# Per-head attend with stacked hi and lo parts, and 32 softmax scalings moved to ScalarE, in a fused chain of four cross-attention layers

## The chip, the cores and the metric

One Trainium2 chip; all 8 cores run the same program, each on one batch element, with no exchange between them. The metric is the device time of the slowest core in microseconds (us). One execution was taken with the profiler; its trace is of core 6.

## What is computed

Four cross-attention layers follow each other on x (112 rows, 256 columns) with one context (375 rows, 512 columns). Layers 0, 1 and 3 ("large") have 16 heads of width 64:

```
q = x @ Wq;  k = ctx @ Wk;  v = ctx @ Wv          # Wq 256x1024, Wk and Wv 512x1024
probs = softmax(q k^T / 8 + col_bias)             # per head, 112 x 375
out   = concat_heads(probs v) @ Wo + bo + x
```

The column bias lowers four chosen context columns by a mask. Layer 2 is smaller: an RMS norm, 16 query heads of width 16 that share 4 key and value heads, no bias. All is float32.

## The kernel before

**Precision.** TensorE multiplies in a faster float32 format with fewer bits. A factor is therefore split in two: ScalarE rounds it (`copy`, line 542, the "hi" part) and VectorE or GpSimd subtracts that from the original (`low`, lines 663 and 839, the "lo" part). A product is three passes, hi by hi, hi by lo and lo by hi (`three`, line 359).

**A pair of heads n** (0 to 31, eight per layer) goes through steps: `scores` (two banks, one a head); `maximum` (VectorE, line 722: adds the bias and takes the row's extreme, 112x375 a head); `exp` (ScalarE, line 585, with the row sum); `normalise` (VectorE, line 728 the reciprocal of the sum, line 732 the scaling of the probabilities; in layers 1 and 2 GpSimd scales head 1, line 860); `transpose` (TensorE, line 478, three chunks of 125 context rows a head); `probs_hi` and `probs_lo` (ScalarE and VectorE split the transposed probabilities into pT); `attend` (TensorE); `attended` (ScalarE copies head 0 of the result into oT, VectorE head 1, line 746); `output` (TensorE, line 520, one matmul into a running sum over the layer's pairs). `result` (line 754) adds the base and gives the next layer's x, which `turn` transposes.

**Attend before.** The stationary operand is the values of two heads side by side (125x128), the moving one the probabilities of both heads (125x224), in three chunks and three passes: 9 matmuls into one bank. Half of the product is not used: head 0's rows of head 1's columns, and the reverse. Layer 2's attend has a hi and lo stack of values in the stationary operand already, and takes 6 matmuls.

```
last = three(dst, lambda a, t: v[a][:, u % RING, t, p * P:(p + 1) * P], weights, TCH)
```

**Fill.** The projections of context to keys (`keys`, 12 matmuls of 376 columns) and values (`values`, 12 of 256) for 12 units of two pairs each don't depend on x. They are placed between the steps by the table FILL. Their results leave two alternating banks through a hi copy on ScalarE and a lo subtraction on VectorE; a third piece waits for the first to be out. Their raw weights are loaded by SyncE's queue and split by ScalarE (hi, 1.0 us each) and GpSimd (lo, four pieces).

**Order.** `order()` writes one list of steps by hand, and every engine goes through it in this order with its own part of each step. `LAGS` says how many pairs later the transposes and the attend come: in layer 0 transpose(n-1) and attend(n-1) follow scores(n), in the others attend(n-2). `normalise(n)` and `exp(n)` come on their engines after the step that follows scores(n). `output` of a pair follows the attend of the next pair, and at the end of a layer its own. An engine that waits holds up all behind it. The waits that matter: attend(n) waits until pT of n is split (`dve_t`) and, as there is one bank for it, until oT of pair n-1 is copied (`act_o`, `dve_o`); output(n) waits for oT of n; `attended` waits for the attend and for the output of two pairs before.

## Time and profile before

| | us |
|---|---|
| median of 3 runs | 230.29 (230.22 to 230.86) |
| the profiled execution, its own time | 230.1 |
| its span on the slowest core, first to last instruction | 228.2 |
| spans of the 8 cores | 226.6 to 228.2 |
| mean granted TensorE clock | 1.0 of full speed on every core (0.998 on one) |

The span is what the engines' rows divide up; 1.9 us lie around it. A row of a group gives the line, engine, operation and tiles, the shapes of output and input, the count, the busy time with the mean of one instruction in ns, and the idle time of the engine ahead of them with what ended it. PE is TensorE, DVE VectorE, ACT ScalarE, POOL GpSimd. The mean of a matmul is its latency: neighbours overlap, so a series is measured by the chain's pieces.

### The profile page before, as it was taken

To read this page: it belongs to the slowest core of one execution; us is meant where nothing else is said; L and a number is where in the kernel's file an instruction comes from. 1 tells how busy PE (TensorE), PEld (TensorE's weight loads), DVE (VectorE), ACT (ScalarE), POOL (GpSimd) and SP (SyncE) were. 2 spreads that over 40 slices of the span, in tenths; PEclk is the share of its full clock that TensorE was granted. 3 is DMA by queue.
4 is the path that set the end of the run, shared out by engine and by line. 5 is a ranking of instruction groups with operands and counts; after the bars stand their busy time and mean duration, and the time that the engine had idled before them with its cause. 6 is when DMAs were issued, how large, how long until landed. Compare 5 with 4: busy or idle time off the path is not lost.

```text
span 228.2 us, 4435 instructions; the slowest of 8 cores (226.6 to 228.2 us)
## 1 busy us (share of the span) xinstructions
PE 217.3 (95%) x1542; PEld 193.8 (85%) x1542; DVE 157.0 (69%) x460; ACT 128.2 (56%) x336; POOL 83.7 (37%) x117
## 2 busy tenths in 40 slices
PE   5499999999999999999999999999999899999994
PEld 5358999899988999899988898888987799888892
DVE  0455578975798545858669874588988258778981
ACT  2144478655667433578557457279676327455650
POOL 1032726952376040229957360026862600000000
DMA  5899879972202571003632203000000000000000
GB/s 117 253 326 294 269 206 288 319 285 96 92 10 85 207 264 80 4 0 95 177 100 95 92 0 95 1 0 3 0 0 1 3 0 4 0 0 3 0 3 20
DMA packets 8293, 22.18 MB, mean 97 GB/s; under 512 B 880, under 2 KB 3808, under 8 KB 7888
## 3 DMA queue, kind: packets, MB, share of 16 engines
q1 hardware_dynamic: 8272, 21.90, 30.8%
q8 instruction: 13, 0.21, 0.4%
q14 instruction: 8, 0.07, 0.1%
HBM read 21.78 MB, written 0.11 MB: 96 GB/s over the span
## 4 chain that ended last, share of the span: by engine, by line
PE 87%; DVE 4%; DMA 3%; issue 2%; ACT 2%; SPq 1%; POOL 1%; DVEq 0%; ACTq 0%
PE bank L359 53%; PE bank L478 10%; PE bank L463 7%; PE bank L520 5%; PE bank L402 4%; DMA wk_raw<-in_wk 3%; PE bank L369 3%; PE bank L495 2%; PE bank L456 1%; DVE pT_lo L663 1%; PE bank L427 1%; POOL probs L860 1%; ACT pT_hi L542 1%; ACT probs L585 1%; ACT v_hi L542 1%
## 5 line engine op out<-in xcount | busy, mean ns | idle before, releaser
L839 POOL TENSOR_TENSOR wv_lo<-wv_raw,wv_hi 128x256 fp32r<-128x256 f32 (+1 forms) x46 | 34.3, 778 | 31.6 <-ACT wv_hi L542 31.6
L359 PE MATMUL bank<-wv_hi,ctxT_hi 128*125 128x256 f32 (+1 forms) x144 | 43.3, 301 | 0.1
L839 POOL TENSOR_TENSOR wk_lo<-wk_raw,wk_hi 128x256 fp32r<-128x256 f32 (+1 forms) x45 | 33.6, 776 | 24.1 <-ACT wk_hi L542 24.1
L359 PE MATMUL bank<-wv_hi,ctxT_lo 128*125 128x256 f32 (+1 forms) x144 | 40.8, 283 | 0.0
L359 PE MATMUL bank<-wv_lo,ctxT_hi 128*125 128x256 f32 (+1 forms) x144 | 40.7, 283 | 0.0
L585 ACT ACTIVATE probs<-probs,neg_max 112x375 f32<-112x375 f32 x64 | 38.2, 605 | 0.0
L542 ACT ACTIVATE pT_hi<-bank 125x336 fp32r<-125x336 f32 x64 | 25.5, 446 | 16.3 <-PE bank L478 16.2
L359 PE MATMUL bank<-ctxT_hi,wk_hi 128*128 128x376 f32 x92 | 32.6, 355 | 0.0
L663 DVE TENSOR_TENSOR pT_lo<-bank,pT_hi 125x336 fp32r<-125x336 f32 x64 | 29.6, 502 | 3.7 <-ACT pT_hi L542 3.5
L359 PE MATMUL bank<-ctxT_lo,wk_hi 128*128 128x376 f32 x92 | 30.8, 335 | 0.0
L359 PE MATMUL bank<-ctxT_hi,wk_lo 128*128 128x376 f32 x92 | 30.7, 333 | 0.0
L478 PEld LDWEIGHTS bank<-ident,probs 112*125 112x125 f32 x192 | 24.2, 188 | 7.4 <-issue 5.1
L478 PE MATMUL bank<-ident,probs 112*125 112x112 f32 x192 | 29.2, 285 | 0.9 <-POOL probs L860 0.8
L663 DVE TENSOR_TENSOR kT_lo<-bank,kT_hi 128x376 fp32r<-128x376 f32 x24 | 13.2, 548 | 22.6 <-ACT kT_hi L542 22.5
L359 PEld LDWEIGHTS bank<-wv_hi,ctxT_hi 128*125 128x125 f32 x144 | 26.8, 186 | 2.1 <-issue 1.5
L860 POOL TENSOR_TENSOR probs<-probs,row_inv 112x375 f32<-112x375 f32 x16 | 13.0, 811 | 41.9 <-DVE row_inv L728 41.9
L542 ACT ACTIVATE kT_hi<-bank 128x376 fp32r<-128x376 f32 x24 | 11.6, 483 | 27.6 <-PE bank L359 24.7
L359 PEld LDWEIGHTS bank<-wv_lo,ctxT_hi 128*125 128x125 f32 x144 | 26.8, 186 | 0.2
L732 DVE TENSOR_SCALAR probs<-probs,row_inv 112x375 f32<-112x375 f32 x48 | 25.7, 536 | 1.7
L359 PEld LDWEIGHTS bank<-wv_hi,ctxT_lo 128*125 128x125 f32 x144 | 26.7, 186 | 0.0
L542 ACT ACTIVATE v_hi<-bank 125x256 fp32r<-125x256 f32 x36 | 13.7, 382 | 22.0 <-PE bank L359 21.7
L663 DVE TENSOR_TENSOR v_lo<-bank,v_hi 125x256 fp32r<-125x256 f32 x36 | 15.1, 422 | 13.9 <-ACT v_hi L542 11.6
(95 smaller groups left out, 443.3 us busy)
## 6 DMA issues: line engine op xcount, KB each, us to landing
wv_raw<-in_wv SPq DMA_DIRECT2D x11, 512.0 KB, 5.2
wk_raw<-in_wk SPq DMA_DIRECT2D x11, 512.0 KB, 4.7
wo<-in_wo SPq DMA_DIRECT2D x3, 1024.0 KB, 13.9
x_wq<-in_wq SPq DMA_DIRECT2D x2, 1024.0 KB, 9.5
wk_raw<-in_wk SPq DMA_DIRECT2D x3, 256.0 KB, 7.7
x_wq<-in_wq SPq DMA_DIRECT2D x1, 768.0 KB, 11.2
ctx_raw<-in_ctxT SPq DMA_DIRECT2D x2, 376.0 KB, 6.0
wv_raw<-in_wv_wide SPq DMA_DIRECT2D x1, 640.0 KB, 5.1
```

Of the source, the lines that this page charges most:

```text
L359: last = nc.tensor.matmul(dst, lhs(a, c), rhs(b, c), start=(i == 0), stop=(i == total - 1))
L369: last = nc.tensor.matmul(dst[:, 0:TP], wk_raw[:, 0, c, p * P:(p + 1) * P], ctx_raw[:, c, :], start=(c == 0), stop=(c == CTC - 1))
L402: last = nc.tensor.matmul(dst[:, p * S:(p + 1) * S], wq[:, i % 2, c, first:first + P], x[:, c, :], start=(c == 0), stop=(c == CC - 1))
L463: last = nc.tensor.matmul(ps_s[e][0:S, 0:TP], qT[a][half(e), u % QUARTERS, p, :], kT[b][half(e), u % RING, p, :], start=(a == b), stop=(a ...
L478: last = nc.tensor.transpose(ps_t[e][0:TK, t * S:(t + 1) * S], probs[:, n % HELD, e, t * TK:(t + 1) * TK], ident[0:S, 0:S])
L520: nc.tensor.matmul(ps_o[0:S, 0:C], oT[:, w % 2, :], weights, start=first, stop=(i == PAIRS - 1)).then_inc(sems["pe_wo"], 1)
L542: return nc.scalar.activation(dst, src, ACT.Copy, scale=scale)
L585: nc.scalar.activation(probs[:, n % HELD, e, :], probs[:, n % HELD, e, :], ACT.Exp, bias=neg_max[:, n % HELD, e:e + 1], scale=-1.0, accum_ ...
L663: return nc.vector.tensor_tensor(dst, src, hi.bitcast(F32), ALU.subtract)
L732: nc.vector.tensor_scalar(probs[:, n % HELD, e, :], probs[:, n % HELD, e, :], row_inv[:, n % HELD, e:e + 1], None, ALU.mult).then_inc(sems ...
L839: return nc.gpsimd.tensor_tensor(dst, raw, hi.bitcast(F32), ALU.subtract)
L860: nc.gpsimd.tensor_tensor(probs[:, n % HELD, 1, :], probs[:, n % HELD, 1, :], row_inv[:, n % HELD, 1:2].to_broadcast([S, T]), ALU.mult).th ...
```

## The change

1. The hi and lo parts of the values lie side by side for each head in one tile `v`, and those of the transposed probabilities in one tile `pT`. A large layer's attend takes one head at a time: stationary the head's 64 hi and 64 lo value columns, moving its 112 hi and 112 lo probability columns, three chunks, so 6 matmuls of 224 columns for a pair. The two heads' products lie behind each other in the bank (448 columns).
2. VectorE sums: rows 0 to 63 hold hi values by hi and by lo probabilities, which a reduction over pairs of columns 112 apart adds into `summed`; rows 64 to 127 hold lo values by hi probabilities, which one addition per head adds to it into oT. ScalarE no longer copies into oT in the large layers. The wait of attend and output is on VectorE alone there.
3. The table NORM replaces POOL_NORM: in layer 0 ScalarE scales both heads, in layers 1 and 2 ScalarE scales head 0 and GpSimd head 1 as before, in layer 3 VectorE scales both as before. ScalarE's scaling stands right behind its exponentials.

```diff
 OUT_LATE = (0, 1, 1, 1)
-POOL_NORM = (0, 1, 1, 0)
+NORM = (("act", "act"), ("act", "pool"), ("act", "pool"), ("dve", "dve"))
 LAGS = ((1, 0), (1, 1), (1, 1), (1, 1))
-def pool_heads(n):
-
-    return sum(POOL_NORM[i // PAIRS] for i in range(n))
+def normed(engine, n, e):
+
+    return sum(NORM[i // PAIRS][j] == engine for i in range(n + 1) for j in range(2) if (i, j) <= (n, e))
 def order():
...
         wo = sb("wo", [P, 2, PAIRS, C])
         kT = split("kT", [P, RING, 2, TP])
-        v = split("v", [TK, RING, TCH, QW])
+        v = sb("v", [TK, RING, TCH, QW // HD, 2, HD], F32R)
         qT = split("qT", [P, QUARTERS, 2, S])
         probs = sb("probs", [S, HELD, 2, T])
-        pT = split("pT", [TK, 2, TCH, 2, S])
+        pT = sb("pT", [TK, 2, TCH, 2, 2, S], F32R)
+        summed = sb("summed", [HD, 2, 2, S])
         oT = sb("oT", [P, 2, S])
         neg_max = sb("neg_max", [S, HELD, 2])
         row_sum = sb("row_sum", [S, HELD, 2])
...
                 return slice(e * HD, (e + 1) * HD)
             g = 2 * (n % 2) + e
             return slice(g * GROUP_ROWS, (g + 1) * GROUP_ROWS)
+
+        def small_pairs(n):
+
+            return min(max(n - 2 * PAIRS, 0), PAIRS)
+
+        def products(e):
+
+            return slice(e * 2 * S, (e + 1) * 2 * S)
+
+        def by_head(src):
+            return src.rearrange("p (h d) -> p h d", d=HD)
         def half(e):
...
             def transpose(n):
                 for e in range(2):
-                    if e == 1 and POOL_NORM[n // PAIRS]:
-                        pe.wait_ge(sems["pool_norm"], pool_heads(n + 1))
-                    else:
-                        pe.wait_ge(sems["dve_norm"], 2 * n - pool_heads(n) + e + 1)
+                    engine = NORM[n // PAIRS][e]
+                    pe.wait_ge(sems[f"{engine}_norm"], normed(engine, n, e))
                     if n:
                         pe.wait_ge(sems["dve_t"], 2 * (n - 1) + e + 1)
...
                 pe.wait_ge(sems["dve_t"], 2 * n + 2)
                 if n:
-                    pe.wait_ge(sems["act_o"], n)
                     pe.wait_ge(sems["dve_o"], n)
-
-                def weights(b, t):
-                    return pT[b][:, n % 2, t].rearrange("p e s -> p (e s)")
-                dst = ps_pv[:, 0:2 * S]
+                if small_pairs(n):
+                    pe.wait_ge(sems["act_o"], small_pairs(n))
                 if n // PAIRS == 2:
                     for t in range(TCH):
                         for b in (HI, LO):
-                            last = nc.tensor.matmul(dst, v2[:, t].rearrange("p g d -> p (g d)"), weights(b, t),
-                                                    start=(t == 0 and b == HI), stop=(t == TCH - 1 and b == LO))
+                            last = nc.tensor.matmul(ps_pv[:, 0:2 * S].rearrange("p (e s) -> p e s", e=2), v2[:, t].rearrange("p g d -> p (g d)"),
+                                                    pT[:, n % 2, t, :, b, :], start=(t == 0 and b == HI), stop=(t == TCH - 1 and b == LO))
                 else:
                     u, p = unit_of(n), n % 2
                     pe.wait_ge(sems["dve_p"], NUMBER[("values", u, TCH - 1)] + 1)
-                    last = three(dst, lambda a, t: v[a][:, u % RING, t, p * P:(p + 1) * P], weights, TCH)
+                    for e in range(2):
+                        for t in range(TCH):
+                            last = nc.tensor.matmul(ps_pv[:, products(e)], v[:, u % RING, t, 2 * p + e].rearrange("p part d -> p (part d)"),
+                                                    pT[:, n % 2, t, e].rearrange("p part s -> p (part s)"), start=(t == 0), stop=(t == TCH - 1))
                 last.then_inc(sems["pe_pv"], 1)
             def output(w):
                 n = OUTPUT_PAIRS[w]
                 layer, i = n // PAIRS, n % PAIRS
-                pe.wait_ge(sems["act_o"], n + 1)
                 pe.wait_ge(sems["dve_o"], n + 1)
+                if layer == 2:
+                    pe.wait_ge(sems["act_o"], small_pairs(n + 1))
                 first = w == 0 or OUTPUT_PAIRS[w - 1] // PAIRS != layer
                 if first and layer:
...
                     last = copy(kT[HI][:, u % RING, p, :], src[:, 0:TP])
                 elif kind == "values":
                     u, t = which
-                    last = copy(v[HI][:, u % RING, t, :], src[0:TK, 0:QW])
+                    last = copy(v[:, u % RING, t, :, HI, :], by_head(src[0:TK, 0:QW]))
                     if u == V2_UNIT:
                         last = copy(v2[:, t, :, 0:HD2], group_columns(src))
                 elif kind == "queries":
...
                     nc.scalar.activation(probs[:, n % HELD, e, :], probs[:, n % HELD, e, :], ACT.Exp, bias=neg_max[:, n % HELD, e:e + 1], scale=-1.0,
                                          accum_out=row_sum[:, n % HELD, e:e + 1]).then_inc(sems["act_exp"], 1)
+            def scale_probs(n):
+                for e in range(2):
+                    if NORM[n // PAIRS][e] == "act":
+                        act.wait_ge(sems["dve_inv"], 2 * n + e + 1)
+                        copy(probs[:, n % HELD, e, :], probs[:, n % HELD, e, :], row_inv[:, n % HELD, e:e + 1]).then_inc(sems["act_norm"], 1)
+
             def probs_hi(n):
                 if n >= 2:
                     act.wait_ge(sems["pe_pv"], n - 1)
                 for e in range(2):
                     act.wait_ge(sems["pe_t"], 2 * n + e + 1)
-                    copy(pT[HI][:, n % 2, :, e, :], chunks(ps_t[e][0:TK], TCH, S)).then_inc(sems["act_t"], 1)
+                    copy(pT[:, n % 2, :, e, HI, :], chunks(ps_t[e][0:TK], TCH, S)).then_inc(sems["act_t"], 1)
             def attended(n):
                 act.wait_ge(sems["pe_pv"], n + 1)
...
                 if kind == "transpose":
                     probs_hi(step[1])
                 elif kind == "attend":
-                    attended(step[1])
+                    if step[1] // PAIRS == 2:
+                        attended(step[1])
                     if step[1] == 2 * PAIRS - 1:
                         act.wait_ge(sems["dve_table"], 1)
...
                 if scored is not None:
                     exp(scored)
+                    scale_probs(scored)
                     scored = None
                 if kind == "scores":
                     scored = step[1]
...
                     last = low(kT[LO][:, u % RING, p, :], src[:, 0:TP], kT[HI][:, u % RING, p, :])
                 elif kind == "values":
                     u, t = which
-                    last = low(v[LO][:, u % RING, t, :], src[0:TK, 0:QW], v[HI][:, u % RING, t, :])
+                    last = low(v[:, u % RING, t, :, LO, :], by_head(src[0:TK, 0:QW]), v[:, u % RING, t, :, HI, :])
                     if u == V2_UNIT:
                         last = low(v2[:, t, :, HD2:], group_columns(src), v2[:, t, :, 0:HD2])
                 elif kind == "queries":
...
                     dve.wait_ge(sems["act_exp"], 2 * n + e + 1)
                     nc.vector.reciprocal(row_inv[:, n % HELD, e:e + 1], row_sum[:, n % HELD, e:e + 1]).then_inc(sems["dve_inv"], 1)
-                    if e == 0 or not POOL_NORM[n // PAIRS]:
+                    if NORM[n // PAIRS][e] == "dve":
                         dve.wait_ge(sems["dve_inv"], 2 * n + e + 1)
                         nc.vector.tensor_scalar(probs[:, n % HELD, e, :], probs[:, n % HELD, e, :], row_inv[:, n % HELD, e:e + 1], None,
                                                 ALU.mult).then_inc(sems["dve_norm"], 1)
...
             def probs_lo(n):
                 for e in range(2):
                     dve.wait_ge(sems["act_t"], 2 * n + e + 1)
-                    low(pT[LO][:, n % 2, :, e, :], chunks(ps_t[e][0:TK], TCH, S), pT[HI][:, n % 2, :, e, :]).then_inc(sems["dve_t"], 1)
+                    low(pT[:, n % 2, :, e, LO, :], chunks(ps_t[e][0:TK], TCH, S), pT[:, n % 2, :, e, HI, :]).then_inc(sems["dve_t"], 1)
             def attended(n):
                 dve.wait_ge(sems["pe_pv"], n + 1)
                 w = write_of(n)
                 if w >= 2:
                     dve.wait_ge(sems["pe_wo"], w - 1)
-                rows = output_rows(n, 1)
-                nc.vector.tensor_copy(oT[rows, w % 2, :], heads_columns(ps_pv[rows], 1)).then_inc(sems["dve_o"], 1)
+                if n // PAIRS == 2:
+                    rows = output_rows(n, 1)
+                    nc.vector.tensor_copy(oT[rows, w % 2, :], heads_columns(ps_pv[rows], 1)).then_inc(sems["dve_o"], 1)
+                    return
+
+                nc.vector.tensor_reduce(summed[:, n % 2], ps_pv[0:HD, 0:4 * S].rearrange("p (e part s) -> p e s part", e=2, part=2),
+                                        op=ALU.add, axis=AX.X).then_inc(sems["dve_sum"], 1)
+                dve.wait_ge(sems["dve_sum"], n + 1 - small_pairs(n))
+                for e in range(2):
+                    last = nc.vector.tensor_tensor(oT[half(e), w % 2, :], ps_pv[HD:P, e * 2 * S:(e * 2 + 1) * S], summed[:, n % 2, e], ALU.add)
+                last.then_inc(sems["dve_o"], 1)
             def result(layer):
```

VectorE in layer 3, from the scaling of pair 29 to the next maximum, before:

```order
L728 RECIPROCAL row_inv<-row_sum 112x1 [waits act_exp]
L732 TENSOR_SCALAR probs<-probs,row_inv 112x375 [waits dve_inv]
L746 COPY oT<-bank 64x112 [waits pe_wo,pe_pv]
L722 ISA probs,neg_max<-bank,ctx_raw 112x375 [waits pe_t,pe_s]
L722 ISA neg_max 112x1
L722 ISA probs,neg_max<-bank,ctx_raw 112x375
L722 ISA neg_max 112x1
L663 TENSOR_TENSOR pT_lo<-bank,pT_hi 125x3x112 [waits act_t] x2
L728 RECIPROCAL row_inv<-row_sum 112x1 [waits act_exp]
```

and now:

```order
L747 RECIPROCAL row_inv<-row_sum 112x1 [waits act_exp]
L751 TENSOR_SCALAR probs<-probs,row_inv 112x375 [waits dve_inv]
L769 TENSOR_REDUCE summed<-bank 64x224 [waits pe_wo,pe_pv]
L773 TENSOR_TENSOR oT<-bank,summed 64x112 [waits dve_sum]
L773 TENSOR_TENSOR oT<-bank,summed 64x112
L741 ISA probs,neg_max<-bank,ctx_raw 112x375 [waits pe_t,pe_s]
L741 ISA neg_max 112x1
L741 ISA probs,neg_max<-bank,ctx_raw 112x375
L741 ISA neg_max 112x1
L682 TENSOR_TENSOR pT<-bank,pT 125x3x112 [waits act_t] x2
L747 RECIPROCAL row_inv<-row_sum 112x1 [waits act_exp]
```

One copy behind the scalings becomes a reduction and two additions, ahead of the next maximum (the ISA rows) and the next pT split.

ScalarE in layer 2, from the exponentials of pair 17 to those of pair 19, before:

```order
L585 ACTIVATE probs,row_sum<-probs,neg_max 112x375 [waits dve_max] x2
L542 ACTIVATE pT_hi<-bank 125x3x112 [waits pe_t,pe_pv]
L542 ACTIVATE pT_hi<-bank 125x3x112 [waits pe_t]
L542 ACTIVATE v_hi<-bank 125x256 [waits pe_p]
L585 ACTIVATE probs,row_sum<-probs,neg_max 112x375 [waits dve_max] x2
L542 ACTIVATE pT_hi<-bank 125x3x112 [waits pe_t,pe_pv]
L542 ACTIVATE pT_hi<-bank 125x3x112 [waits pe_t]
L542 ACTIVATE oT<-bank 32x112 [waits pe_wo,pe_pv]
L542 ACTIVATE wk_hi<-wk_raw 128x1024 [waits pe_p,dma_wk0]
L542 ACTIVATE wv_hi<-wv_raw 128x1024 [waits pe_p,dma_wv0]
L542 ACTIVATE kT_hi<-bank 128x376 [waits pe_p]
L585 ACTIVATE probs,row_sum<-probs,neg_max 112x375 [waits dve_max] x2
```

and now:

```order
L596 ACTIVATE probs,row_sum<-probs,neg_max 112x375 [waits dve_max] x2
L553 ACTIVATE probs<-probs,row_inv 112x375 [waits dve_inv]
L553 ACTIVATE pT<-bank 125x3x112 [waits pe_t,pe_pv]
L553 ACTIVATE pT<-bank 125x3x112 [waits pe_t]
L553 ACTIVATE v<-bank 125x4x64 [waits pe_p]
L596 ACTIVATE probs,row_sum<-probs,neg_max 112x375 [waits dve_max] x2
L553 ACTIVATE probs<-probs,row_inv 112x375 [waits dve_inv]
L553 ACTIVATE pT<-bank 125x3x112 [waits pe_t,pe_pv]
L553 ACTIVATE pT<-bank 125x3x112 [waits pe_t]
L553 ACTIVATE oT<-bank 32x112 [waits pe_wo,pe_pv]
L553 ACTIVATE wk_hi<-wk_raw 128x1024 [waits pe_p,dma_wk0]
L553 ACTIVATE wv_hi<-wv_raw 128x1024 [waits pe_p,dma_wv0]
L553 ACTIVATE kT_hi<-bank 128x376 [waits pe_p]
L596 ACTIVATE probs,row_sum<-probs,neg_max 112x375 [waits dve_max] x2
```

A scaling that waits for VectorE's reciprocal stands behind each pair of exponentials, ahead of the pT split and the raw weights.

## Rows read from the trace of the kernel before

**Rows 1.** The page's busy time, share and instructions of each engine.

```profile
PE 217.3 (95%) x1542; PEld 193.8 (85%) x1542; DVE 157.0 (69%) x460; ACT 128.2 (56%) x336; POOL 83.7 (37%) x117
```

**Rows 2.** The page's chain that ended last, shares by engine.

```profile
PE 87%; DVE 4%; DMA 3%; issue 2%; ACT 2%; SPq 1%; POOL 1%; DVEq 0%; ACTq 0%
```

**Rows 3.** Groups by line and shape, TensorE: count | busy us, mean ns | idle.

```profile
L359 PE MATMUL bank<-pT_hi,v_hi 125*128 125x224 f32 x72 | 20.5, 285 | 0.3 <-DVE oT L746 0.3
...
L495 PE MATMUL bank<-pT_hi,v 125*128 125x224 f32 x24 | 6.4, 299 | 0.4 <-DVE oT L746 0.4
```

**Rows 4.** The chain in order of time: start us, us, what.

```profile
35.03 1.01 PE bank L359 x9
...
74.81 0.66 PE bank L520 x2
...
133.79 3.08 PE bank L359 x21
...
138.77 0.67 PE bank L520 x2
...
154.25 0.68 PE bank L495 x6
...
223.09 1.24 PE bank L359 x9
```

**Rows 5.** Groups by line and shape, VectorE and ScalarE.

```profile
L585 ACT ACTIVATE probs<-probs,neg_max 112x375 f32<-112x375 f32 x64 | 38.2, 605 | 0.0
...
L663 DVE TENSOR_TENSOR pT_lo<-bank,pT_hi 125x336 fp32r<-125x336 f32 x64 | 29.6, 502 | 3.7 <-ACT pT_hi L542 3.5
...
L746 DVE COPY oT<-bank 64x112 f32<-64x112 f32 x24 | 6.7, 277 | 2.8 <-PE bank L359 2.1
...
L542 ACT ACTIVATE oT<-bank 64x112 f32<-64x112 f32 x24 | 6.1, 256 | 11.0 <-PE bank L359 10.9
...
L666 DVE SCALAR_TENSOR_TENSOR qT_lo<-bank,qT_hi 128x224 fp32r<-128x224 f32 x14 | 5.5, 391 | 4.1 <-ACT qT_hi L542 4.0
...
L542 ACT ACTIVATE ctxT_hi<-ctx_raw 128x376 fp32r<-128x376 f32 x4 | 1.8, 508 | 4.5 <-DMA wk_raw<-in_wk 4.5
...
L768 DVE TENSOR_REDUCE is_low<-ident 128x1 f32<-128x64 f32 x1 | 0.2, 220 | 0.6 <-POOL ident L833 0.6
```

**Rows 6.** Line 732's groups, stretches 30 to 80 and 186 to 228 us.

```profile
L732 DVE TENSOR_SCALAR probs<-probs,row_inv 112x375 f32<-112x375 f32 x15 | 9.6, 642 | 0.5
...
L732 DVE TENSOR_SCALAR probs<-probs,row_inv 112x375 f32<-112x375 f32 x16 | 6.7, 417 | 0.6
```

**Rows 7.** Busy us by stretch: length, PE, PEld, DVE, ACT, POOL; clock, DMA share, GB/s.

```profile
153.60:160.40 6.80, 6.80 (x50) 6.06 (x49) 5.85 (x20) 6.72 (x18) 4.18 (x6) 1.00 0.01 2
194.84:225.90 31.06, 30.29 (x226) 25.89 (x226) 23.86 (x77) 16.49 (x52) 0.00 (x0) 1.00 0.00 1
```

**Rows 8.** VectorE's timeline, layer 3: start us, us, instruction [idle before].

```profile
195.29 0.42 DVE L663 TENSOR_TENSOR v_lo<-bank,v_hi 125x256 fp32r<-125x256 f32 x1 [0.60 <-ACT v_hi L542]
...
224.36 0.28 DVE L746 COPY oT<-bank 64x112 f32<-64x112 f32 x1 [1.52 <-PE bank L359]
225.48 0.42 DVE L754 TENSOR_TENSOR x_after<-bank,x_base 112x256 f32<-112x256 f32 x1 [0.84 <-PE bank L520]
```

**Rows 9.** Timelines of ScalarE and VectorE, end of layer 0.

```profile
72.74 0.49 ACT L542 ACTIVATE kT_hi<-bank 128x376 fp32r<-128x376 f32 x1 [0.38 <-PE bank L359]
...
73.82 0.53 DVE L663 TENSOR_TENSOR kT_lo<-bank,kT_hi 128x376 fp32r<-128x376 f32 x1
74.39 0.28 DVE L746 COPY oT<-bank 64x112 f32<-64x112 f32 x1
```

**Rows 10.** Timelines of GpSimd and VectorE, layer 1.

```profile
111.55 0.80 POOL L860 TENSOR_TENSOR probs<-probs,row_inv 112x375 f32<-112x375 f32 x1
...
132.91 0.28 DVE L746 COPY oT<-bank 64x112 f32<-64x112 f32 x1
...
137.50 0.55 DVE L663 TENSOR_TENSOR kT_lo<-bank,kT_hi 128x376 fp32r<-128x376 f32 x1 [1.36 <-ACT kT_hi L542]
```

**Rows 11.** Timelines of ScalarE and GpSimd, layer 2.

```profile
155.91 1.04 ACT L542 ACTIVATE wk_hi<-wk_raw 128x1024 fp32r<-128x1024 f32 x1
...
162.70 0.82 POOL L860 TENSOR_TENSOR probs<-probs,row_inv 112x375 f32<-112x375 f32 x1
```

More of the change, by code:

```diff
@@ L250, in program @@
             pe_p pe_s pe_t pe_pv pe_wo
-            act_ctx act_wk act_wv act_wk2 act_p act_exp act_t act_o act_root
-            dve_ctx dve_p dve_wv dve_max dve_inv dve_norm dve_t dve_o dve_acc dve_step dve_table dve_ms dve_xn
+            act_ctx act_wk act_wv act_wk2 act_p act_exp act_norm act_t act_o act_root
+            dve_ctx dve_p dve_wv dve_max dve_inv dve_norm dve_t dve_sum dve_o dve_acc dve_step dve_table dve_ms dve_xn
             pool_const pool_wk pool_wv pool_wk2 pool_norm pool_base"""
@@ L892, in _ @@
                     scored = None
-                if step[0] == "scores" and POOL_NORM[step[1] // PAIRS]:
+                if step[0] == "scores" and "pool" in NORM[step[1] // PAIRS]:
                     scored = step[1]
```

## The prediction

> **What bounds the kernel now.** I read the busy times first: TensorE works 95% of the span, VectorE 69%, ScalarE 56% [rows 1]. The chain of waits agrees: 87% of what ended last is TensorE [rows 2]. So a saving on TensorE counts at first sight, and the question is which other engine it meets. The third view is the stretch of layer 3 by engine: VectorE is busy for 23.86 of 31.06 us, 77%, where GpSimd does nothing [rows 7]. The last view is the timeline around the ends of the layers, where little fill (key and value projections) is left between a pair's steps.
>
> In a fused program of four attention layers each pair of heads n goes through scores, maximum (VectorE), exponential (ScalarE), scaling, transposes, split into hi and lo, attend, and the copy into oT. The next attend needs the one bank back, so it waits for oT of the pair before.
>
> **What the change saves on TensorE.** An attend of a large layer is 9 matmuls of 224 columns and takes 1.01 us, an attend of layer 2 six of the same width and 0.68 us [rows 4]. That is 0.112 us each. The line's means, 0.285 and 0.299 us, are latencies of overlapping instructions and must not be added [rows 3]. The new attend has six such matmuls with as many weight columns, so I price it at 0.67 us: 0.34 us less per pair, 24 pairs, 8.2 us if every bit of it arrived. The Trainium skill, "TensorE: Matmul & The Clock Gate", section Back-to-back issue gap, gives 81 ns per matmul at 128 columns and 131 ns at 512 in a stream of weight loads and matmuls; an estimate between them at 224 is 93 ns, and the saving would be 6.7 us. The trace shows 112 ns at this width, and the sum goes by that.
>
> **What it adds on VectorE.** The copy of 64x112 (0.277 us) becomes a reduction that reads 448 elements per partition and two additions of 64x112. VectorE's instructions from PSUM grow evenly: 112 elements 0.277, 224 elements 0.391, 336 elements 0.502 us [rows 5], 1.0 ns an element. At 448 that gives 0.61 us; the only reduction in the trace reads 64 elements from SBUF in 0.220 us [rows 5], which fits the same slope. With the addition's wait for the reduction and two additions of 0.277 us, a little overlapped, a pair's sum takes 1.14 us, 0.86 more than the copy, or 20.6 us over 24 pairs. The price is bounded below by a reduction that costs only its 224 outputs (0.391 us, pair +0.62) and above by one with a quarter more (+1.0). I take 0.86. The Trainium skill, "VectorE: DVE Perf Modes", section The perf-mode tier table, lets a reduction run at one element a cycle only; by that the lower bound falls away.
>
> VectorE loses 32 of 48 scalings. These cost 0.642 us in layer 0, where GpSimd works beside them, and 0.417 us in layer 3, where it is idle [rows 6]; but layer 3 is the one layer that keeps both. So VectorE is relieved in layer 0 (two scalings less, 1.28, against 0.86 more), about even in layer 1, relieved in layer 2, and in layer 3 it only gains work.
>
> **What it moves to ScalarE.** 32 scalings of 112x375. The nearest row is a copy of 128x376 from SBUF, 0.508 us; an exponential of the same size takes 0.605 [rows 5]. I take 0.50, bounded by 0.42 and 0.65. In return 24 copies into oT of 0.256 us go. What counts is the place: the scalings stand directly behind the exponentials and ahead of the next split of pT, of a piece, or of raw weights.
>
> **Layer 0.** Attends of pairs 0 to 4 each arrive: ScalarE's extra us per pair delays only the first of two fill pieces, whose bank is wanted a piece and an attend later. 5 x 0.34 = 1.7 us. At the end the cover is gone. The kT_hi copy starts at 72.74 after 0.38 us of idle [rows 9]; two scalings from 72.36 push it to 73.3, its end to 73.8, kT_lo (0.53) ends at 74.35, and the sum of pair 6 ends 1.14 later, at 75.5. The output matmul of that pair, at 74.81 now [rows 4], goes to 75.6: 0.8 late, savings of pairs 5 and 6 included. Pair 7's gain goes to the same wait one output later. Net -0.9.
>
> **Layer 1.** GpSimd's scaling of pair 10 ends at 112.35 [rows 10] behind a queue of weight splits that nothing shortens, so what pairs 8 and 9 save runs into it; pair 10 leaves -0.25. For pairs 11 to 15 the sums come too densely. The copy of pair 13, 0.28 from 132.91 [rows 10], becomes a sum that ends at 134.05 at the earliest, and at 134.5 if ScalarE's scaling puts the pT_lo before it off by its whole 0.5. Attend 14 heads a stretch that starts at 133.79 [rows 4] and waits for this sum, so it comes no earlier than now, and what four pairs saved is gone. Three matmuls less (0.34) make up for its late start; the key projection in the same stretch ends as now, and kT_lo at 138.05 [rows 10]. Sum 15 then ends at 139.2, and the output at 138.77 [rows 4] starts at 139.35: +0.6. Net +0.3.
>
> **Layer 2.** Attends do not change. ScalarE takes head 0's scaling; between 153.6 and 160.4 it works 6.7 of 6.8 us [rows 7], so two or three scalings less their overlap delay wk_hi at 155.91 by 1.0 us and GpSimd's queue with it. Its scaling at 162.70 [rows 11] releases the transposes on the chain, and moves by 0.95. Net +0.9 (between 0, if GpSimd catches up, and 1.5).
>
> **Layer 3.** VectorE's 23.86 us [rows 7] plus 8 x 0.86 = 6.88 make 30.74. It must also be idle for 0.60 before the first maximum, for the last attend (0.67 and 0.2 to start it, where 1.52 stand now), and 0.84 for the last output [rows 8]. Together 33.05 against 31.06 us: +2.0, in place of the 2.7 that TensorE would save. The chain's 223.09 [rows 4] shows where: attend 31 waits for oT of pair 30.
>
> **Sum.** -0.9 + 0.3 + 0.9 + 2.0 = +2.3 us. The profiled execution took 230.1 us (span 228.2, 1.9 around it), 0.2 under the median of 230.29. 230.1 + 2.3 = 232.4 us, 0.9% above the median.
>
> **Rivals.** (1) TensorE's saving arrives in layers 0 to 2 because VectorE has 31% idle [rows 1] and sums fall into it: 16 x 0.34 = 5.4 us less, layer 3 still +2.0: 226.7 us. It decides if oT is ready before the next output and attend in the ends of layers 0 and 1, that is if ScalarE's scalings delay nothing there. For it: the first five pairs do have room. Against: the ends above. Were layer 3 hidden too it would be 221.9. (2) The reduction costs its outputs, +0.62 per pair: layer 3 gives +0.1, layers 0 and 1 gain 0.25 and 0.4 more: 2.3 - 1.9 - 0.65 = -0.3, 229.8 us, no difference. (3) ScalarE becomes the bound: at 0.65 a scaling it is 0.15 x 16 = 2.4 later in layer 0, of which half meets waits (1.2); layer 2 gives 1.5 instead of 0.9 (0.6), and the ends of layers 0 and 1 come 0.3 later each (0.6): 232.4 + 2.4 = 234.8 us.
>
> **Chances.** Forecast 0.50 (own range 231 to 234), rival 3 0.15, rival 2 0.15, rival 1 0.20. A measurement tells 0.3% (0.7 us) from no change. Slower 0.65, same 0.15, faster 0.20. The range goes from 226.5, rival 1, to 235.0, rival 3.
>
> **What would show it.** Matmuls 1470 in place of 1542 and TensorE's busy share falling towards 91%; a reduction near 0.61 us; VectorE busy for about 30 us of layer 3 with TensorE waiting there for oT; the output of pair 6 waiting for the sum; kT, pT and weight splits later on ScalarE. It is wrong if the reduction is well under 0.5 us, if layer 3 does not grow, or if the ends of layers 0 and 1 come 3 us earlier than now.

## The result: 3.5% slower

The changed kernel takes 238.75 us (median of 4 runs, 237.86 to 238.91) against 230.44 us for the kernel before beside it: ratio 1.0347, interval 1.0325 to 1.0369. The forecast was 232.4 us, its range ended at 235.0. Slower was right, the size was not. Some executions fall into a slower state, with a lower granted clock on one die; all ratios here leave those out (of scale_late two of four runs remain).

The page of the changed kernel: busy us (share of the span) and instructions; then the chain that ended last.

```profile
PE 216.1 (91%) x1470; PEld 187.7 (79%) x1470; DVE 160.2 (68%) x476; ACT 139.2 (59%) x344; POOL 84.7 (36%) x117
...
PE 44%; DVE 26%; ACT 11%; POOL 7%; issue 7%; DMA 3%; SPq 1%; DVEq 0%; ACTq 0%
```

By busy shares VectorE looks as before [rows 1]. The chain tells the difference: TensorE held 87% of it [rows 2], now 44%, and 22 points went to VectorE. Its groups (count | busy us, mean ns | idle before):

```profile
L769 DVE TENSOR_REDUCE summed<-bank 64x224 f32<-64x448 f32 x24 | 14.6, 608 | 2.4 <-PE bank L509 2.4
L773 DVE TENSOR_TENSOR oT<-bank,summed 64x112 f32<-64x112 f32 x48 | 13.3, 277 | 1.2
...
L553 ACT ACTIVATE probs<-probs,row_inv 112x375 f32<-112x375 f32 x32 | 18.4, 600 | 0.6
...
L696 DVE SCALAR_TENSOR_TENSOR chosen<-col,tok,chosen 112x375 f32<-112x375 f32 x3 | 2.9, 963 | 0.1
...
L596 ACT ACTIVATE probs<-probs,neg_max 112x375 f32<-112x375 f32 x64 | 38.3, 603 | 8.9 <-DVE neg_max L741 8.6
```

The prices hold: reduction 0.608 us for 0.61, additions 0.277. A scaling takes 0.600 us by itself, two in a row overlap and take 1.11 (0.55 each, forecast 0.50). Attends of six matmuls on the chain, followed at once by other work of TensorE:

```profile
63.12 0.66 PE bank L509 x6
...
134.73 0.68 PE bank L509 x6
```

What is new is the last line of the groups: the exponentials, which waited for nothing [rows 5], wait 8.6 us for VectorE's maxima.

**By layer.** The last addition of a layer (x_after) marks its end; layer 0 is counted from the start of the span to the start of that addition, the others from one addition to the next. The table has the medians over all eight cores of each profiled execution, in us. The lengths of layers 1 and 2 agree between the cores of a run and between equal versions to 0.1 us (sum_late apart). Layer 0's end spreads by 1.2 to 4.0 us over the cores of a run, and its median by 0.9 between versions with an equal layer 0; smaller differences there are not read. Each version below is explained under Experiments.

| | ratio to before | layer 0 | layer 1 | layer 2 | layer 3 |
|---|---|---|---|---|---|
| before | 1 | 80.08 | 58.68 | 40.69 | 45.36 |
| after | 1.0347 | 82.07 | 60.20 | 41.80 | 48.64 |
| difference (forecast) | | +2.0 (-0.9) | +1.5 (+0.3) | +1.1 (+0.9) | +3.3 (+2.0) |
| attend_alone | 1.0231 | 81.41 | 59.46 | 40.61 | 48.22 |
| scalings_alone | 1.0053 | 80.30 | 59.18 | 41.61 | 45.33 |
| no_sum | 0.9805 | 78.43 | 57.39 | 41.52 | 43.16 |
| no_sum_old_scalings | 0.9723 | 77.61 | 56.79 | 40.63 | 43.16 |
| no_tokens | 1.0138 | 78.83 | 58.95 | 41.78 | 48.46 |
| before_no_tokens | 0.9993 | 80.78 | 58.62 | 40.70 | 45.34 |
| scale_late | 1.0162 | 79.16 | 59.66 | 41.28 | 48.54 |
| sum_late | 1.0785 | 85.17 | 62.81 | 42.77 | 51.94 |
| tail_tuned | 1.0269 | 82.92 | 60.18 | 41.80 | 47.22 |
| tail_busy | 1.0383 | 82.64 | 60.20 | 41.79 | 49.19 |
| layer3_relief | 1.0163 | 81.98 | 59.46 | 40.62 | 46.74 |
| relief_and_tail | 1.0119 | 81.44 | 59.46 | 40.62 | 46.75 |
| mixed_a | 1.0038 | 80.67 | 58.40 | 40.61 | 46.25 |
| mixed_b | 0.9939 | 78.90 | 59.36 | 40.62 | 44.57 |
| mixed_c | 0.9955 | 80.52 | 58.68 | 40.61 | 44.52 |
| mixed_best | 0.9908 | 78.77 | 58.38 | 40.63 | 44.56 |
| layer0_plain | 0.9933 | 79.86 | 58.41 | 40.64 | 44.55 |
| layer0_half | 0.9883 | 79.00 | 58.40 | 40.62 | 44.52 |

**Layer 0 is a loop now.** The chain of waits of the changed kernel, one pair of it (start us, us, what):

```profile
40.82 0.23 ACT probs L553
...
41.34 0.59 ACT probs L553
41.93 0.28 ACT v L553
...
42.23 0.42 DVE v L682
42.65 0.51 DVE kT_lo L682
43.16 0.54 DVE summed L769
...
44.31 0.93 DVE chosen L694
...
45.27 0.55 DVE probs L741
...
46.30 0.84 DVE pT L682 x2
...
47.18 0.93 PE bank L509 x6
```

Two scalings on ScalarE put off the copies of v and kT; VectorE, in order, waits for them and with it the sum; behind the sum stands a step of the token bias (`chosen`), then the maximum and the pT split that the attend waits for. No matmul of the fill is on this chain.

The scalings are not needed for this. In attend_alone, where ScalarE scales nothing, the chain of core 6 goes the same way, after the last addition of a sum:

```profile
43.29 0.28 DVE oT L773
...
43.60 0.95 DVE chosen L694
...
44.58 0.55 DVE probs L741
...
45.60 0.84 DVE pT L682 x2
...
46.49 0.93 PE bank L509 x6
```

**Layer 2** went the way that was forecast, a little less far. From the addition that ends layer 1 to the hi split of wk are 17.21 us (before 16.45, to the 155.91 of rows 11), and to GpSimd's scaling behind the weight splits 23.92 (before 23.24): +0.76 and +0.68, where the forecast had 1.0 and 0.95. First the addition of the kernel before, then the three lines of the changed one:

```profile
139.46 0.42 DVE L754 TENSOR_TENSOR x_after<-bank,x_base 112x256 f32<-112x256 f32 x1 [0.84 <-PE bank L520]
...
143.54 0.43 DVE L782 TENSOR_TENSOR x_after<-bank,x_base 112x256 f32<-112x256 f32 x1 [0.78 <-PE bank L531]
...
160.75 1.04 ACT L553 ACTIVATE wk_hi<-wk_raw 128x1024 fp32r<-128x1024 f32 x1
...
167.46 0.80 POOL L888 TENSOR_TENSOR probs<-probs,row_inv 112x375 f32<-112x375 f32 x1
```

**The end of layer 3.** TensorE's last steps on core 6, and on core 0 of the same execution:

```profile
227.38 1.50 PE L509 MATMUL bank<-pT,v 125*128 125x224 f32 x6 [0.92 <-DVE oT L773]
...
230.24 1.59 PE L509 MATMUL bank<-pT,v 125*128 125x224 f32 x6 [0.50 <-issue]
...
233.15 1.20 PE L531 MATMUL bank<-wo,oT 128*112 128x256 f32 x2 [0.46 <-DVE oT L773]
```

```profile
226.20 0.90 PE L509 MATMUL bank<-pT,v 125*128 125x224 f32 x6 [0.93 <-DVE oT L773]
...
228.45 0.90 PE L509 MATMUL bank<-pT,v 125*128 125x224 f32 x6 [0.92 <-issue]
...
230.66 0.69 PE L531 MATMUL bank<-wo,oT 128*112 128x256 f32 x2 [0.88 <-DVE oT L773]
```

The windows (columns as in rows 7) show the clock, core 6 first:

```profile
200.85:227.35 26.50, 24.53 (x178) 20.68 (x178) 25.59 (x85) 14.82 (x43) 0.00 (x0) 1.00 0.00 1
226.00:230.00 4.00, 2.82 (x11) 1.92 (x11) 3.18 (x9) 0.90 (x2) 0.00 (x0) 0.69 0.00 0
230.00:236.00 6.00, 3.64 (x10) 2.17 (x10) 1.74 (x5) 0.00 (x0) 0.00 (x0) 0.50 0.04 12
```

```profile
226.00:230.00 4.00, 2.66 (x16) 1.89 (x16) 2.80 (x7) 0.00 (x0) 0.00 (x0) 1.00 0.00 0
```

Up to 227.35 us VectorE is busy 25.59 of 26.50 us, 97%. Then TensorE waits for sums, 0.5 to 0.9 us at a time. On core 6 its granted clock falls to 0.50 (1.2 of 2.4 GHz) and its steps take 1.7 to 1.8 times as long; core 0 waits 0.9 us at a time and keeps 1.00. Layer 3 takes 47.2 and 47.4 us on the two cores that keep the clock to the last attend, 48.3 on the two where only that attend is slow, and 49.0 to 49.1 on the other four.

Where the clock is kept, the chain ahead of attend 30 is VectorE alone from 199.3 to 226.1 us, with at most 0.3 us between two of its instructions (core 0):

```profile
220.58 0.53 DVE summed L769
...
221.74 0.55 DVE probs L741
...
222.76 0.83 DVE pT L682 x2
...
224.97 0.53 DVE summed L769
...
226.20 0.90 PE bank L509 x6
```

### The profile page after: what moved, and what is told of

Read it like the earlier page. It is cut to its first block, busy times and chain, and to the rows that moved or that the text cites. A ratio compares the mean times of both kernels' runs of the same rounds, so it can differ in the third digit from the quotient of the medians.

```text
span 237.1 us, 4255 instructions; the slowest of 8 cores (234.1 to 237.1 us)
## 1 busy us (share of the span) xinstructions
PE 216.1 (91%) x1470; PEld 187.7 (79%) x1470; DVE 160.2 (68%) x476; ACT 139.2 (59%) x344; POOL 84.7 (36%) x117
## 4 chain that ended last, share of the span: by engine, by line
PE 44%; DVE 26%; ACT 11%; POOL 7%; issue 7%; DMA 3%; SPq 1%; DVEq 0%; ACTq 0%
PE bank L371 22%; DVE probs L741 6%; DVE pT L682 5%; DVE summed L769 4%; POOL wv_lo L867 4%; PE bank L414 4%; PE bank L381 3%; PE bank L488 3%; DMA wk_raw<-in_wk 3%; PE bank L509 3%; PE bank L531 3%; ACT probs L596 3%; DVE oT L773 3%; ACT probs L553 3%; POOL wk_lo L867 2%
## 5 line engine op out<-in xcount | busy, mean ns | idle before, releaser
L553 ACT ACTIVATE pT<-bank 125x336 fp32r<-125x336 f32 x64 | 25.7, 447 | 16.9 <-PE bank L488 16.7
L488 PE MATMUL bank<-ident,probs 112*125 112x112 f32 x192 | 30.2, 288 | 3.5 <-POOL probs L888 1.3
L682 DVE TENSOR_TENSOR pT<-bank,pT 125x336 fp32r<-125x336 f32 x64 | 29.6, 501 | 3.3 <-ACT pT L553 3.0
L371 PEld LDWEIGHTS bank<-wv_hi,ctxT_hi 128*125 128x125 f32 x144 | 26.8, 186 | 2.5 <-issue 1.5
L371 PEld LDWEIGHTS bank<-wv_lo,ctxT_hi 128*125 128x125 f32 x144 | 26.8, 186 | 0.2
L509 PE MATMUL bank<-pT,v 125*128 125x224 f32 x144 | 22.1, 292 | 4.6 <-DVE pT L682 1.9
L682 DVE TENSOR_TENSOR v<-bank,v 125x256 fp32r<-125x256 f32 (+1 forms) x39 | 15.3, 406 | 15.2 <-ACT v L553 15.1
L509 PEld LDWEIGHTS bank<-pT,v 125*128 125x128 f32 x144 | 19.4, 201 | 6.7 <-issue 4.1
```

The source lines that it names most:

```text
L371: last = nc.tensor.matmul(dst, lhs(a, c), rhs(b, c), start=(i == 0), stop=(i == total - 1))
L488: last = nc.tensor.transpose(ps_t[e][0:TK, t * S:(t + 1) * S], probs[:, n % HELD, e, t * TK:(t + 1) * TK], ident[0:S, 0:S])
L509: last = nc.tensor.matmul(ps_pv[:, products(e)], v[:, u % RING, t, 2 * p + e].rearrange("p part d -> p (part d)"), pT[:, n % 2, t, e].rear ...
L553: return nc.scalar.activation(dst, src, ACT.Copy, scale=scale)
L682: return nc.vector.tensor_tensor(dst, src, hi.bitcast(F32), ALU.subtract)
```

## Experiments

**The two parts alone** (attend_alone, scalings_alone).

```diff
-NORM = (("act", "act"), ("act", "pool"), ("act", "pool"), ("dve", "dve"))
+NORM = (("dve", "dve"), ("dve", "pool"), ("dve", "pool"), ("dve", "dve"))
```

> The new attend with its sums, the scalings where they were before (VectorE and GpSimd). Theory A (the sums, standing in VectorE's order ahead of the next maximum, cost the time): no better than the change, 237 to 243 us, since VectorE gets its 32 scalings back. Theory B (the scalings on ScalarE cost it): 228 to 232 us.

The other one has the attend and its two copies as before, with the changed kernel's NORM.

> The old attend, 32 scalings on ScalarE as in the change. Theory A: 230 to 232 us, near the kernel before. Theory B: 235 us or more.

By itself the attend costs 2.31% (5.3 us) and the scalings 0.53% (1.2 us); the change with both costs 3.47% (8.0 us), so 1.5 us are their interaction, some 0.2 to 0.5 in each layer. Most of the loss is the attend's with its sums, yet at 236.0 us it is below theory A's 237. Layer 2's loss is nearly all the scaling's (-0.1 and +0.9 alone, +1.1 together).

**Without the sum** (no_sum; then with the scalings as before too).

```diff
-                nc.vector.tensor_reduce(summed[:, n % 2], ps_pv[0:HD, 0:4 * S].rearrange("p (e part s) -> p e s part", e=2, part=2),
-                                        op=ALU.add, axis=AX.X).then_inc(sems["dve_sum"], 1)
...
-                    last = nc.vector.tensor_tensor(oT[half(e), w % 2, :], ps_pv[HD:P, e * 2 * S:(e * 2 + 1) * S], summed[:, n % 2, e], ALU.add)
...
+                nc.vector.tensor_copy(oT[half(1), w % 2, :], ps_pv[HD:P, 2 * S:3 * S]).then_inc(sems["dve_o"], 1)
```

> The change with its sums left out: the reduction and two additions of a pair become one copy of 64x112 on VectorE and one on ScalarE, as before (of the product only some parts reach oT, so the terms with lo parts are wrong or missing); the six matmuls and the scalings stay. Theory A: 225 to 230 us, the saving of TensorE shows. Theory B: 234 us or more.

> The new attend without the sums (one plain copy of head 1 on VectorE and one of head 0 on ScalarE take their place, so the lo parts are left out of oT) and with the scalings where they were before. Theory A: TensorE's saving of 8.2 us arrives wherever nothing is added elsewhere; 221.5 to 224 us, and 2 to 4 us under the version without sums that has ScalarE's scalings (226.5). Rival, ScalarE's scalings cost nothing by themselves: 226 to 227 us.

Both leave out the terms with lo parts that the sum would add, so their output is not right. TensorE's saving is real: without sums and with the old scalings layers 0 to 3 give 2.5, 1.9, 0.1 and 2.2 us, 6.6 of the 8.2 on paper. In the changed kernel the sums undo it and more: 5.4% lie between 1.0347 and 0.9805.

**The sum behind the next maximum** (sum_late), so that the maximum no longer waits for it.

```diff
                 if kind == "scores":
                     maximum(step[1])
+                    if held is not None:
+                        sum_and_bias(held)
...
```

> The change with one edit in VectorE's order: where a pair's scores follow its attend, the sum and the token step behind it come after the next maximum, not ahead of it. Theory A, as order: 231 to 235 us. Theory A, as sheer work of VectorE: 237 us or more, no difference.

Theory A as order fell, and 249.0 us is not the "no difference" of the other reading either: every layer is longer, by 10 us in all. TensorE's waits ahead of attends grow from 4.6 to 11.3 us on core 6. There is one bank, and an attend waits for the sum of the pair before; put behind the next maximum, that sum keeps the bank for longer. That this wait is what grew is read from the code; most of it stands in the profile without a releaser.

**The token steps** (no_tokens; before_no_tokens takes them out of the kernel before).

```diff
-                    if step[1] < 2 * BIAS_STEPS:
-                        token_bias(1 + step[1] // BIAS_STEPS, step[1] % BIAS_STEPS)
```

> The changed kernel without the steps on VectorE that work out the token biases of layers 1 and 3 during layers 0 and 1 (their scores take layer 0's bias instead, so the output differs). Theory A, layer 0 and layer 1 are a loop VectorE, ScalarE, VectorE in which the sum and the token step of a pair stand in series (sum 1.15 us, token step up to 1.0 us): without the steps layer 0 ends 3 to 6 us earlier than in the changed kernel and layer 1 another 2 to 4, the whole 230 to 234 us. Rival, the loss there is from ScalarE's scalings alone and VectorE has slack: less than 1.5 us for both layers, 237 us or more.

> The kernel before, without its token bias steps on VectorE in layers 0 and 1. Theory A, the steps cost time only where the sums and ScalarE's scalings stand in the same loop: at most 1 us here, 229.3 to 230.4 us, against 5.2 us in the changed kernel. Rival, they are on the path in any version: 225 to 227 us, and the last run says nothing of the loop.

The first leaves out the biases of layers 1 and 3. It saves 2% in the changed kernel: 3.2 us of layer 0, and 1.25 of layer 1 where 2 to 4 were expected. The kernel before loses nothing by the same steps; they are hidden there and on the chain here.

**ScalarE's scaling behind the next copy** (scale_late).

```diff
                 if scored is not None:
                     exp(scored)
-                    scale_probs(scored)
+                    unscaled = scored
...
+                if first is not None and kind in ("keys", "values"):
+                    scale_probs(first)
...
```

> The changed kernel, but ScalarE's two scalings of a pair come one step later in its order, behind the next copy of keys or values instead of ahead of it. Theory B, what ScalarE's scalings cost is their place ahead of the copies that give fill banks back: layer 2 loses its 1.1 us, layers 0 and 1 get 0.5 to 1 us shorter each, 236 to 237.5 us. Rival, in layers 0 and 1 it is the loop from scaling to transposes to the low parts and the next sum that ends last, and a later scaling makes it longer: 239.5 us or more, with layer 2 at most 0.5 us shorter.

Layer 0 is 2.9 us shorter, three times what was expected, layers 1 and 2 are 0.5 shorter each, and layer 2 was to give 1.1. With this place layer 0 is 0.9 us shorter than in the kernel before, about as much as equal versions differ. VectorE's timeline there (core 0), around a sum of layer 0:

```profile
46.09 0.62 DVE L777 TENSOR_REDUCE summed<-bank 64x224 f32<-64x448 f32 x1
46.74 0.57 DVE L781 TENSOR_TENSOR oT<-bank,summed 64x112 f32<-64x112 f32 x2
47.34 0.61 DVE L704 SCALAR_TENSOR_TENSOR chosen<-col,tok,chosen 112x375 f32<-112x375 f32 x1
48.45 0.42 DVE L690 TENSOR_TENSOR v<-bank,v 125x256 fp32r<-125x256 f32 x1 [0.50 <-ACT v L553]
```

The same stretch of the changed kernel (core 6):

```profile
49.21 0.60 DVE L769 TENSOR_REDUCE summed<-bank 64x224 f32<-64x448 f32 x1
49.84 0.57 DVE L773 TENSOR_TENSOR oT<-bank,summed 64x112 f32<-64x112 f32 x2
50.44 1.12 DVE L696 SCALAR_TENSOR_TENSOR chosen<-col,tok,chosen 112x375 f32<-112x375 f32 x1
51.60 0.42 DVE L682 TENSOR_TENSOR v<-bank,v 125x256 fp32r<-125x256 f32 x1
```

VectorE has a gap of 0.50 again in place of a queue, the token step takes 0.61 and not 1.12, and from 45.13 to 61 us this version's chain is TensorE alone. That the longer step stands beside GpSimd's weight splits is what the trace suggests; no run separates it.

**The granted clock** (tail_busy, tail_tuned): matmuls that nobody reads, in TensorE's waits of the last 10 us.

```diff
+BUSY = {("transpose", 4 * PAIRS - 1): 3, ("attend", 4 * PAIRS - 2): 4, ("attend", 4 * PAIRS - 1): 2, ("output", write_of(4 * PAIRS - 1)): 2}
...
+                for _ in range(count):
+                    nc.tensor.matmul(ps_s[0][:, 0:P], ident[:], ident[:], start=True, stop=True)
```

> The changed kernel with 5, 10, 5 and 9 matmuls of 128 columns that nobody reads, put on TensorE ahead of the transposes of pair 31, of attend 30, of attend 31 and of the last output, where TensorE waits for VectorE in the last ten us. Theory A, part of layer 3's excess is the granted clock: in the profile of the change it stands at 0.50 (1.2 GHz) from 228 us on, and attends 30 and 31 take 1.50 and 1.60 us in place of 0.67; if the engine keeps busy the clock stays at 1.00, layer 3 is 1.5 to 2 us shorter, about 237.0 us. Rival: the clock falls for another reason or the long attends are waits, and the time stays at 238.7 or rises by the added matmuls (up to 1 us).

With 5, 10, 5 and 9 the clock stayed at 1.00 on all cores, but the added matmuls took longer than the waits: layer 3 at 49.2 us on all cores, ratio 1.0383, 239.2 us where 237.0 was expected. That shows what the clock does but not what it costs, so again with 3, 4, 2 and 2, as in the diff:

> The changed kernel with dummy matmuls in the same four places as before, but only 3, 4, 2 and 2 of them (about 0.24 us each by the last run, where 5 took 1.28 us and 10 took 2.41), so that they fit into TensorE's waits and put nothing off. Theory C, the clock: in the changed kernel's profile layer 3 takes 47.2 to 47.4 us on the two cores whose clock stays at 1.00 up to the last attend, and 49.0 to 49.1 us on four cores whose clock is 0.50 by then. With the clock kept at 1.00 all cores take 47.2 to 47.6 us and the kernel 236.8 to 237.4 us. Rival, the difference between those cores has another cause: some cores still take 49 us, and the time stays within 0.3% of 238.7.

```profile
227.95 0.90 PE L518 MATMUL bank<-pT,v 125*128 125x224 f32 x6
...
230.20 0.90 PE L518 MATMUL bank<-pT,v 125*128 125x224 f32 x6 [0.48 <-issue]
...
232.41 0.69 PE L540 MATMUL bank<-wo,oT 128*112 128x256 f32 x2 [0.43 <-DVE oT L784]
```

Layer 3 takes 47.20 to 47.23 us on all eight cores: 1.8 to 1.9 us less than on the slowest cores of the changed kernel, for 11 matmuls more. The kernel is 0.8% faster than the changed one (1.0269 for 1.0347).

**Relief for layer 3** (layer3_relief: NORM ends with ("act", "pool"), the rest as before, ratio 1.0163; then with the tail's matmuls, ratio 1.0119).

> The new attend with its sums in all layers, scalings of layers 0 to 2 as in the kernel before, and in layer 3 one scaling on ScalarE and one on GpSimd, which has no other work there. Theory A: layer 3 is bound by VectorE's work alone, 30 us of it; two scalings less per pair (2 x 0.417 x 8 = 6.7 us) take it off the chain, TensorE's saving of 2.7 us arrives and layer 3 is 5 to 6 us shorter than with the attend alone (236.0): 230 to 231 us. Rival, layer 3 is bound by the series of maximum, exponential, scaling, split and sum of a pair, in which a scaling elsewhere only takes another engine's time: 234 us or more.

> The version with scalings as before in layers 0 to 2 and layer 3's on ScalarE and GpSimd (233.6), with the dummy matmuls of 3, 4, 2 and 2. Its profile had layer 3 at 46.75 us on seven cores and 47.94 on the one whose clock fell. Theory C: all cores near 46.8, 232.5 to 233.3 us; it does not beat the kernel before, since layers 0 and 1 still carry their sums beside the token steps (2 to 2.6 us) and layer 3 its last three sums. Rival, the relieved layer gains as much as VectorE's work falls by: 230 us or less.

My theory failed: 6.7 us of scalings leave VectorE in layer 3 (busy 38.4 of 47.2 us with them, 33.0 of 46.7 without), and the layer takes 46.75 us where the clock is kept, 0.5 less than 47.22. VectorE's work is one limit at the end of layer 3, as its chain of 26.8 us shows, but a second one stands 0.5 us behind it. In relief_and_tail the chain is mostly TensorE again; it leaves it for 3.0 us from 208.94 us on (an addition, the maxima, the pT split, ScalarE's scaling), and behind the last attend for the sum. Those are steps of a pair in series, whichever engine does them.

**Sums only in some pairs** (mixed_a, b, c): in the others nine matmuls and two copies as before, with the values of their unit stored as two heads hi, two heads lo.

```diff
+PLAIN = (6, 7, 12, 13, 14, 15, 30, 31)
...
+                elif plain(n):
+                    last = three(ps_pv[:, 0:2 * S].rearrange("p (e s) -> p e s", e=2), ..., TCH)
```

> Scalings as in the kernel before; the new attend with its sum in most pairs, but pairs 6, 7, 12 to 15, 30 and 31 by nine matmuls and two plain copies as before. Theory A, a sum costs only where little fill stands between a pair's steps: layer 3 (where pairs up to 29 had come 0.97 us early and the last two steps lost 4.6) takes 44.4 to 45 us in place of 45.36 before and 48.2 with all sums, layer 1 57.8 to 58.5 in place of 58.68 and 59.46, layer 0 0.5 to 1 us less than before: 228 to 229.5 us, faster than both. Rival, every sum costs (VectorE's work sets the end over the whole layer): layer 3 46 us or more, layer 1 59 or more, 231.5 us or more.

> As the last one, but layer 0 with both scalings on ScalarE behind the next copy, and nine matmuls for pairs 6, 7, 14, 15 and 28 to 31. Theory A: layer 0 0.9 to 1.8 us less than before, layer 1 between 58.3 and 59.1 us, layer 3 about 44.7 to 45.2 us: 227.5 to 229 us. Rival, every sum costs: layer 1 within 0.2 us of its 59.46, layer 3 half-way between 45.4 and 48.2: 230.5 us or more.

> Scalings as in the kernel before; sums only in pairs 0 to 3, 8, 9, 24 and 25, nine matmuls in all others of the large layers. Theory A: each of these eight pairs keeps up to its 0.34 us (0.7 to 1.3 us in layer 0, 0 to 0.7 in layers 1 and 3): 228 to 229.5 us, and no layer longer than before. Rival, every sum costs: layers 0, 1 and 3 each at or above the kernel before, 230.3 us or more.

All three missed their range for the time: 231.4 us for 228 to 229.5, 229.3 for 227.5 to 229, 229.6 for 228 to 229.5. The layers show where. In layer 1, sums in pairs 8 to 11 give 58.40 us, also in 12 and 13 59.36, which is what the rival of mixed_b named, everywhere 59.46. But with sums in 8 to 11 the layer is 0.3 shorter than before (58.68), so it is not every sum that costs: nearly all the damage is in two pairs. In layer 3, sums in all pairs give 47.22 (clock kept), up to 29 46.25, up to 27 44.57, up to 25 44.52. In layers 1 and 3 a sum costs only towards the end, as theory A has it, but the border in layer 3 lies two pairs earlier than mixed_a put it.

**The mixture the layers point to**, and two variants for layer 0 (with no sum there; with sums in pairs 0 to 3).

> Layer 0 with both scalings on ScalarE behind the next copy and sums in pairs 0 to 5; layer 1 with sums in pairs 8 to 11, layer 3 with sums in pairs 24 to 27; scalings elsewhere and all other attends as in the kernel before. Layers are separate, so that their measured lengths add up (78.9, 58.40, 40.62 and 44.57 us): 222.5 us to the last result against 224.9 before, 228.0 to 228.6 us in all. Rival, the layers are not separate (what one saves, the next one waits for): 229.3 us or more.

> As the last one, but no sum in layer 0 at all (nine matmuls for pairs 0 to 7). Theory A: the attend's saving in pairs 0 to 5 is layer 0's gain, so it goes back to 80.0 to 80.5 us, and the time is 1.0 to 1.6 us above the last version. Theory B: the scalings on ScalarE behind the copies are the gain by themselves, and layer 0 stays at 78.8 to 79.3 us.

> As the first one, but sums in layer 0 only in pairs 0 to 3 and in layer 3 only in pairs 24 and 25. Theory A: the first four pairs bring two thirds of the saving, layer 0 79.2 to 79.6 us, layer 3 44.5 us, 228.3 to 229.0 us. Rival, pairs 4 and 5 lose beside the token steps what they save: 228.2 us or less.

The lengths add up: 0.9908 (0.9883 to 0.9933), 228.33 us, 0.9% faster than the kernel before and 4% faster than the changed one. Layer 0 is 78.8 to 79.2 us in the four versions that have late scalings and sums, 80.1 and 80.8 in the two with the old attend and scalings. Without sums it is 79.86, 1.1 us longer than with six, which speaks for the attend's saving but is little more than the 0.9 by which equal versions differ; it lies in neither range, and the time (0.9933, 0.9909 to 0.9957) can't be told from the six pairs' either. The last variant, 228.08 us and 0.9883 (0.9855 to 0.9912), falls on the rival's side and can't be told from the first.

## Why the prediction was wrong, point by point

- **Prices** were right: attend 0.66 to 0.68 us for 0.67, reduction 0.608 for 0.61; two scalings 1.11 for 1.00. Rival 2 (a reduction at 0.391) is out, and so is the lower bound that the Trainium skill, "VectorE: DVE Perf Modes", section The perf-mode tier table, argued against. Six matmuls in 0.66 to 0.68 us are 0.110 to 0.113 us each, as before, not the 93 ns that was estimated between the figures of the Trainium skill, "TensorE: Matmul & The Clock Gate", section Back-to-back issue gap.
- **Layer 0** is the step that failed, and the largest: +2.0 for -0.9. "Attends of pairs 0 to 4 each arrive" put their sums at nothing. Without sums the layer takes 78.43 us in place of 82.07, so they cost 3.6 where the attend saves 2.5; with the old scalings they cost 3.8 (81.41 and 77.61). The step of the token bias, which follows the sum on VectorE, was in no term at all; it was hidden before (0.9993 without) and is on the chain now, and 3.2 us go with it. "ScalarE's extra us per pair delays only the first of two fill pieces" looked at the fill bank alone: the late copy delays VectorE, whose lo part of it stands in order before the sum, the token step, the maximum and the pT split. That place takes back what VectorE gains by losing two scalings a pair: 2.9 us by scale_late. That scale_late then shows the forecast's -0.9 is luck, as its terms are others.
- **Layer 1**: +1.5 for +0.3. The place was right (the sums of the last pairs come too densely), the size not: the sums of pairs 12 and 13 alone cost 0.96 us, the scalings 0.74 (60.20 against 59.46), and the token steps that I left out 1.25. These overlap and do not add up.
- **Layer 2** was right in mechanism and nearly in size: +1.1 for +0.9. The weight split and GpSimd's scaling come 0.76 and 0.68 us later; the rest of the 1.1 has no shown cause.
- **Layer 3**: with the clock kept it is +1.9 for +2.0. The sum behind that number, VectorE's whole work and three waits, has the right engine at the end, but is supported only in part: taking 6.7 us of that work away gave 0.5. The sums of the last four pairs cost 2.65 us (47.22 against 44.57), more than the whole loss; that it is because little fill stands between their steps is argued. The clock term, up to 1.9 us on the cores that end last, was missing altogether: the forecast took 0.67 us for attends on a TensorE that it had itself made wait.
- **Rivals.** Rival 1 had the wrong sign in layers 0 to 2. Rival 3 named ScalarE as cause and ended nearest, but by slower scalings rather than by their place.

Open: how the interaction of 1.5 us splits between place and waiting time, what the token steps cost with the scalings where they were before or behind the copies (no run takes them out there), and why some cores of one execution keep the clock and others lose it.

## What to carry to other kernels

An operation put on an engine that goes through its steps in order can cost more than its own time, by what stands behind it: write down the queue from it to the next thing that TensorE waits for, with the steps that seem to have nothing to do with the change. Judge a layer by its last pairs, where the fill is gone, and apply a change only to the steps with cover: the new attend is 2.3% slower everywhere (3.5% with the scalings) and, in 14 of the 24 pairs, with ScalarE's scalings kept to layer 0 and moved behind the copies, about 1% faster. If a change makes TensorE wait at the end, price the steps there at the lower clock too.

## What the runs showed of the hardware

- In the changed kernel the granted clock fell to 0.50 on six of eight cores at the end, where TensorE had waits of 0.5 to 0.9 us between short steps, and not on the two others, which waited as well: attends 1.50 and 1.59 us instead of 0.90 in the same view. Eleven matmuls that nobody reads, put into the waits, kept it at 1.00 to the last attend on all eight.
- A matmul of the identity, 128 by 128 in float32, costs 0.24 us (ten in 2.41 us in tail_busy; the trace has two records for each).
- The same token step of VectorE on 112x375 took 0.61 us in scale_late and 1.12 us in the changed kernel.
